# Gate's down weights behind the first table, pair weights' split one block sooner, two mlp pieces among the first stacks, next chunk's preparation earlier

### What is the reference?

```python
idx = x + OFFSETS[None, :]
e = emb[idx]                                   # 2048 x 24 x 32
z = e.mean(axis=2)
a = relu(z @ se_w1.T)                          # gate: down to 3
A = relu(a @ se_w2.T)                          # gate: up to 24
v = e * A[:, :, None]
# for each of the 276 pairs i < j, on e and on v:
#   p = (t[:, i] @ bl_W[i, j] + bl_b[i, j]) * t[:, j]
concat_p = concatenate([bilinear(e), bilinear(v)], axis=1)
h = bn_relu(concat_p @ w1 + b1, g1, be1)       # 64 wide
h = bn_relu(h @ w2 + b2, g2, be2)              # 32 wide
out = sigmoid((h @ w3 + b3).squeeze(1))
```

### What does the change do?

The down weights of the gate are issued behind table 0 instead of behind table 5. The split of the pair weights runs one block earlier on ScalarE and on VectorE. Of the four mlp pieces, two are issued where all four were, the third behind the stack of the second field and the fourth behind that of the third. The schedule constants of the preparation of the next chunk move to earlier groups.

```diff
-ROWS_AT = ((8, 22, 50), (8, 26, 52), (12, 36, 54))
-HIDDEN_AT = (54, 56, 58)
+ROWS_AT = ((8, 20, 44), (8, 24, 46), (12, 34, 50))
+HIDDEN_AT = (48, 50, 54)
 HIDDEN_APART = 2
-GATES_AT = ((59, 60, 61), (61, 62, 63), (63, 64, 65))
-FIRST_SPLIT_AT = (63, 65, 66)
-SPLIT_AT = {6: 1, 22: 2, 34: 3, 45: 4, 54: 5}
+GATES_AT = ((53, 54, 55), (55, 56, 57), (58, 59, 60))
+FIRST_SPLIT_AT = (60, 60, 62)
+SPLIT_AT = {6: 1, 22: 2, 34: 3, 45: 4, 51: 5}
...
             load_table(0)
+            sp.dma_start(gate_down[:].rearrange("p j r -> p (j r)"), down).then_inc(down_in, 16)
             load_table(1)
             sp.dma_start(w_low, pair_weights).then_inc(w_in, 16)
             sp.dma_start(up_raw, up).then_inc(up_in, 16)
             for J in range(2, NB):
                 load_table(J)
-            sp.dma_start(gate_down[:].rearrange("p j r -> p (j r)"), down).then_inc(down_in, 16)
             sp.dma_start(pair_bias[:], biases).then_inc(bias_in, 16)
...
-            for c in range(MLP_PIECES):
+            def load_mlp_late(c):
                 last = (mlp_groups[c].stop * 2 * M1 - 1) // TABLE
                 sp.wait_ge(hot_used, PICK * (last + 1 if last < NB else NB))
                 load_mlp(c)
+
+            load_mlp_late(0)
+            load_mlp_late(1)
...
                 for i in users[1:4]:
                     build_stack(i, n)
+                    if n == 0 and users.index(i) < 3:
+                        load_mlp_late(users.index(i) + 1)
                 swap(0, n)
...
             for J in range(NB):
-                if J == 3:
+                if J == 2:
                     act.wait_ge(w_in, 16)
                     nc.scalar.copy(w_high, w_low).then_inc(hi_w, 1)
...
-                if J == 2:
+                if J == 1:
                     dve.wait_ge(hi_w, 1)
                     nc.vector.tensor_tensor(w_low.bitcast(F32R), w_low, w_high.bitcast(F32), ALU.subtract).then_inc(lo_w, 1)
```

### What does the profiler show before the change?

How to read it: one execution, slowest core, us unless ns; L and a number is a source line. 1 busy time by engine, 2 the same in 40 slices (tenths; PEclk the granted TensorE clock), 3 DMA queues, 4 the chain that set the end, 5 groups by cost and what they waited for, 6 DMA issues and landing times.

```text
span 568.6 us, 6900 instructions
## 1 busy us (share of the span) xinstructions
PE 505.9 (89%) x2482; PEld 213.7 (38%) x2482; DVE 449.6 (79%) x418; ACT 74.1 (13%) x83; POOL 288.1 (51%) x296
## 2 busy tenths in 40 slices
PE   3838953999999999999999799999997999999973
PEld 1313321444444434444444344444443344444420
DVE  4748954787997988879979797878796888899852
ACT  3133230101002002010012012010110100000014
POOL 5777774477777777777777777773000000000000
PEclk9878875999999999999999999999999899999996
DMA  6454999536555586365557564564573662556800
GB/s 148 143 140 84 218 330 228 140 63 159 125 139 122 138 193 160 89 152 121 138 123 188 121 165 115 125 142 111 121 176 71 151 149 64 137 115 157 187 17 1
DMA packets 49295, 77.70 MB, mean 137 GB/s; under 512 B 14514, under 2 KB 22122, under 8 KB 48110
## 3 DMA queue, kind: packets, MB, share of 16 engines
q1 hardware_dynamic: 40046, 72.53, 52.1%
q0 software_dynamic: 9216, 4.74, 4.8%
HBM read 14.30 MB, written 0.01 MB: 25 GB/s over the span
## 4 chain that ended last, share of the span: by engine, by line
PE 75%; DVE 4%; DMA 2%; issue 2%; SPq 1%; ACT 1%; DVEq 0%
PE sums L534 42%; PE Y L520 28%; DVE Q L828 2%; PE sums L498 2%; PE Y L489 2%; DMA EV<-EV 1%; SPq L405 1%; PE Y L507 1%; PE Y L625 1%; DVE HL L809 1%; DMA stack<-HL 0%; PE Y L628 0%; ACT HL L742 0%; DVE a_stack L797 0%; DVE EV L803 0%
## 5 line engine op out<-in xcount | busy, mean ns | idle before, releaser
L828 DVE SCALAR_TENSOR_TENSOR Q<-Y,pair_bias,EV 128x1024 f32<-128x1024 f32 x264 | 324.5, 1278 | 68.0 <-PE Y L520 39.5
L476 POOL DMA_INDIRECT nat<-in_emb,xs x288 | 286.6, 995 | 98.9 <-issue 87.2
L534 PE MATMUL sums<-Q,mlpW 128*64 128x512 f32 x1104 | 260.3, 604 | 0.0
L520 PE MATMUL Y<-stack,pairW 128*128 128x512 f32 x624 | 177.4, 419 | 19.9 <-issue 10.9
L520 PEld LDWEIGHTS Y<-stack,pairW 128*128 128x128 f32 x624 | 109.7, 191 | 119.1 <-issue 79.2
L534 PEld LDWEIGHTS sums<-Q,mlpW 128*64 128x64 f32 x1104 | 70.8, 137 | 140.3 <-issue 127.9
L688 ACT CAST HL<-EV 128x1024 fp32r<-128x1024 f32 x24 | 25.0, 1048 | 183.2 <-DMA stack<-HL 149.9
L588 PE MATMUL Y<-HL,mlpW 125*32 125x512 bf16 x480 | 37.8, 446 | 4.7 <-DVE HL L779 4.7
L779 DVE TENSOR_SCALAR HL<-Q,H 125x2048 bf16<-125x2048 f16 x48 | 33.7, 758 | 9.7 <-PE Y L588 9.7
L809 DVE TENSOR_TENSOR HL<-EV,HL 128x1024 fp32r<-128x1024 f32 x24 | 29.2, 1215 | 1.1 <-ACT HL L688 1.1
L661 ACT COPY EV<-Y 128x1024 f32<-128x1024 f32 x12 | 12.2, 1015 | 134.2 <-PE Y L489 119.9
(11 more groups left out here) (54 smaller groups left out, 90.7 us busy)
## 6 DMA issues: line engine op xcount, KB each, us to landing
stack<-HL SPq DMA_DIRECT2D x368, 128.0 KB
mix<-EV SPq DMA_DIRECT2D x24, 256.0 KB, 3.8
nat<-in_emb,xs POOLq DMA_INDIRECT x288
mlpW<-in_mlp_weights SPq DMA_DIRECT2D x3, 1088.0 KB, 11.7
EV<-EV SPq DMA_DIRECT2D x24, 128.0 KB, 2.5
mlpW<-in_emb SPq DMA_DIRECT2D x6, 500.0 KB
pairW<-Q SPq DMA_DIRECT2D x8, 320.0 KB, 6.7
pairW<-EV SPq DMA_DIRECT2D x8, 320.0 KB, 5.4
```

Of the source, the lines that this page charges most:

```text
L476: nc.gpsimd.indirect_dma_start(nat[:, nat_slot(J, n), t, r * E:(r + 1) * E], None, emb, bass.IndirectOffsetOnAxis(ap=xs[:, n * TB + t, f:f ...
L520: mm = nc.tensor.matmul(Y[slot][:, s, :], pairW[:, tile * PARTS:(tile + 1) * PARTS], stack[:, field_at(i, n)[1], s, :], start=(k == 0), st ...
L534: mm = nc.tensor.matmul(acc(n)[s * M1:(s + 1) * M1, :], mlpW[:, g, s, :], Q[:, where, s, :], start=(g == 0), stop=(g == NG - 1))
L828: nc.vector.scalar_tensor_tensor(out=Q[:, at % Q_SLOTS, :, :], in0=Y[slot][:], scalar=pair_bias[:, g:g + 1], in1=second, op0=ALU.add, op1= ...
```

### How long did it take before?

| what | value |
|---|---|
| time, median of 3 runs | 568.91 us (568.27 to 569.59) |
| the profiled execution's own time, its span | 570.39 us, 568.6 us |
| TensorE matmul busy | 505.9 us (89%) |
| VectorE busy | 449.6 us (79%) |
| ScalarE busy | 74.1 us (13%) |
| GpSimd gathers: busy, idle before them | 286.6 us, 98.9 us (x288) |
| TensorE busy from 105 to 185 us | 80.00 of 80.00 us, granted clock 1.00 |
| TensorE share of the chain that ended last | 75% |

### What was predicted before the run?

TensorE was taken to bound the kernel once groups run, starving at the start and chunk boundaries. Gains 8.0 + 5.3 + 8.4 = 21.7 us gave 547 us; with 2 us kept back, 549 us, range 544 to 556 us.

### What happened to the run time?

Change in run time: -2.5%.

| | before | after |
|---|---|---|
| time, median (lowest to highest) | 569.25 us (568.27 to 570.42, 4 runs) | 556.53 us (555.44 to 557.21, 4 runs) |
| ratio of the times, 95% interval | | 0.9751 (0.9721 to 0.9781) |
| span of the profiled execution | 568.6 us | 553.6 us |
| TensorE matmul busy | 505.9 us (89%) | 502.6 us (91%) |

The kernel got 12.7 us faster by the medians, which by themselves give a ratio of 0.978, inside the interval. The two profiled spans differ by 15.0 us, as the profiled execution after is the fastest of its four (555.44 us) and the one before nearly the slowest of its (570.39 us). The forecast was 549 us in a range of 544 to 556 us: the way was right, and the gain too high. The median lies 7.5 us above the forecast and 0.5 us above the range; the ratio taken of the 568.91 us of the first table gives 554.7 us, inside it.

A forecast was written before the change was run, and what follows sets the result against it.

The forecast's parts named there:

- VectorE's 7.98 us of waiting: At the start: down weights loaded behind table 0 arrive in time, so row picking ends about 8.0 us sooner.
- The first stack's own way: At the start: issue to group 0 falls from 9.0 to about 3.7 us with mlp pieces moved, saving 5.3 us.
- The sooner split of the pair weights: At the start: adds no work and lets the spreading run under the row picking; no separate size given.
- the last term: At chunk boundaries: halves split four or more groups sooner remove stands of 1.72 and 3.70 us and 3.0 us of clock, 8.4 us.
- the forecast's way to a slower kernel: Among the stacks: two late mlp pieces delay those behind in full, 2 x 11.7 us, giving 571 us; slower: chance 0.03.

### Why the forecast came near at the start and was too high at the chunk boundaries

**The main cause of the gain is the start, and there the gate's down weights.** The forecast said that VectorE's 7.98 us of waiting would go and the picking of rows would end 8.0 us sooner. With the down weights alone moved behind table 0, the first stack was issued at 75.69 us and not at 85.53 us, 9.84 us sooner, and the kernel took 562.8 us where the kernel before took 570.4 us beside it (ratio 0.988). The mechanism was as forecast; the term was 1.8 us too small.

**The first stack's own way**, from its issue to group 0 (the first group of pairs), was said to shorten by 5.3 us, from 9.0 to 3.7 us, once two mlp pieces were loaded earlier and two behind stacks. It went from 8.97 to 5.17 us, 3.8 us. The term was too large because 3.7 us is the time that TensorE stood at the third chunk boundary, and not a stack's way. In the trace before, that stack was issued 4.48 us ahead of its first use:

```profile
435.70 2.51 SPq L405 DMA_DIRECT2D stack<-HL  x4
...
440.18 1.19 PE L520 MATMUL Y<-stack,pairW 128*128 128x512 f32 x2 [3.72 <-DMA stack<-HL]
```

With all four pieces put back ahead of the stacks, and all else as changed, the way was 13.56 us and the kernel took 564.2 us, so the place of the late pieces matters; with the down weights alone moved it was 9.00 us with four pieces ahead. By the Trainium skill ("DMA: Bandwidth & Descriptors", section "Anatomy of one DMA — SWDGE (gpsimd) path") a DMA on GpSimd's path costs about 2.0 us, mostly for the confirmation of its last bytes, plus its bytes at 436 GB/s, which for 128 KB makes an estimate of 2.3 us. The swaps of 128 KB here, issued by SyncE and so on another path, landed in a median of 2.8 us.

Together the two terms came to 13.3 us in the forecast and to 13.92 us in the trace (group 0 at 80.58 us, before at 94.50 us). That they agree so well is partly luck: one was too small by 1.8 us and the other too large by 1.5 us.

**The sooner split of the pair weights** was said to let their spreading run under the picking. It does run there, and it is worth nothing: with the split put back one block later the kernel took 555.6 us (556.5 us as changed), and group 0 started 1.4 us earlier, not later.

**The step that failed is the last term: 8.4 us from splitting the next chunk's halves four or more groups sooner** (TensorE's stands of 1.72 and 3.70 us and 3.0 us of lower clock). With the schedule constants put back and the start left as changed, the kernel took 559.5 us and its span was 2.3 us longer than the changed kernel's; so the whole earlier preparation is worth some 2 to 3 us by the traces and by the medians (556.5 us as changed), and about 5 us by the ratios, whose intervals just overlap. The forecast counted the stands before the boundaries and took it that an earlier split removes them at no price. That came near at the third boundary alone, where chunk 2 got 5.3 us shorter (119.11 to 113.84 us) of the 6.7 us forecast there, the clock staying at 1.00 where it had been 0.85. Chunk 1 got 0.2 us longer, and chunk 0 by 2.1 us, or by 3.4 us from its group 11 on, where a different clock at its start no longer counts. In these first two chunks the earlier work got in the way of other work in in-order queues:

- *On SyncE.* In chunks 0 and 1 the next chunk's first stack is issued at group 60, ahead of the stack of field 22, which is issued at group 62 and which is needed first, by group 68. TensorE stood 1.79 and 1.23 us ahead of group 68. With only these two stacks exchanged both stands went, chunk 0 got 1.9 us and chunk 1 1.5 us shorter, and the kernel took 553.3 us (ratio 0.971, against 0.975 as changed; the intervals overlap slightly). In chunk 2 the split is at group 62, behind field 22, and its gain came.
- *On ScalarE.* The hidden sums of the next chunk at group 48 sit behind the high part of block 5 at group 46, which waits for a stack of block 3. In chunk 0 VectorE stood 2.79 us and TensorE 1.59 us for it. With the split of block 5 put back to group 54 both stands went, and the kernel took 554.8 us; what that is worth in the whole time stayed within the noise, as another wait grew in the same run.

Chunk 0 had no stand at its boundary to win back to begin with: the forecast's 1.72 and 3.70 us belong to the second and third boundary; its split moved by three groups (63 to 60), not by four.

**The late mlp pieces** were the forecast's way to a slower kernel, at 2 x 11.7 us. They cost something, not that: the swap of block 0, a copy by DMA that group 10 needs, lands behind them (11.4 us after its issue, 5.7 us before the change), and VectorE stood 2.2 us for it, of which 0.95 us stayed (its multiplications were 13.92 us ahead of the kernel before at group 9, 12.97 us at group 11). With all four pieces ahead of the stacks this stand is not there. In the run with block 5 split later the same wait was 4.2 us.

### What carries over to other kernels?

When work is moved earlier, look in each in-order queue at what it now stands in front of: a transfer that was late for its own user can, moved forward, delay another whose user comes first. Price such a move place by place: count a stand as won only where there was one, and charge every chunk for the new order. A tiny transfer behind large ones can be the costliest of a start; here 9 KB moved forward let the first stack be issued 9.8 us sooner. And a stand of an engine is not the duration of what it waits for; read that from the issue.

### What did the runs show of the hardware?

The wait that the trace names can be the wrong one where an instruction waits for several: TensorE's 1.79 us ahead of group 68 were put down to VectorE, and went when two DMAs changed places. And DMAs issued sooner did not all drain sooner: with the spreading of the pair weights begun one block earlier, the two mlp pieces behind it took 17.9 us to land, and 9.7 us without that, for the same bytes. Over each whole kernel the median landing of the mlp pieces of 1088 KB was 15.6 to 17.0 us in the five kernels that split the pair weights sooner and 9.7 to 11.7 us in the three that did not, the kernel before among them; the cause stays open.
